# Attention with one product per head and sums turned to query rows, residual added on PE, statistics of x in one go

## The chip, the cores and the metric

The kernel runs on one core of a Trainium2 chip. A core has a matrix engine (PE, with weight loads shown apart as PEld), a vector engine (DVE), a scalar engine (ACT), a general one (POOL), and queues that start transfers (SP, and those of ACT and POOL). Each engine works through its own instructions in order and waits for semaphores that others raise. The metric is the device time of one launch in microseconds, the median of the runs.

## The reference, cut to what matters

For 32 sequences of 128 tokens with 128 features: a layer norm, cross attention to a context with 16 heads of 8 features, the residual, a second layer norm, a mixture of 8 experts of which each token takes 2, and the residual.

```python
x = x + attention(layernorm(x), ctx)
    # query = q @ w_q.T + b_q ; key, value likewise from ctx
    # scores = einsum('bhqd,bhkd->bhqk', query, key) * 8 ** -0.5, causal
    # attn = softmax(scores) ; out = einsum('bhqk,bhkd->bhqd', attn, value)
    # return out @ w_o.T + b_o
x = x + moe(layernorm(x))
    # logits = x @ gate_w.T ; top 2 of 8 ; probs = softmax(top values)
    # out = sum over e of combine[e] * ((silu(x @ wg.T) * (x @ wu.T)) @ wd.T)
```

## The kernel before, in words

The program is written engine by engine; every order is the order of the code, and every dependence is a semaphore. It has three stages.

**Set-up, to about 72 us.** Eight groups of four blocks (`project`) are normalised, turned, multiplied by the weights of q, k and v, split into high and low f16 halves and stacked into `qc` and `kc`; v goes to `v`. The layer norm's statistics (`moments`, `root`, `inverse_root`) come in parts by how x arrives: DVE takes mean and variance, ACT the square root, DVE four refining steps and `nm`. The part for blocks 16 to 31 is done while project 2 runs, and behind its root ACT loads the table that Exp needs. POOL meanwhile scales and splits the expert weights.

**The attention loop.** It has 64 rounds `u`, two for each block `b`, eight heads each. In round `u` PE makes masks and scores of round u + 1 (for the maxima) and the transposed scores of round `u`; DVE takes the negated maxima of round u + 1 (`maxima`); PE transposes them (the product with `negx`, into `M1`), ACT copies them to `negT`, PE subtracts them from the scores (`shift`), ACT takes the exponential into `pr`. Then PE multiplies with the values of round u - 1 (`pv`): for each of two slots four products with `vz`, which holds v spread over zeros, and four with `oz`, ones at the same places, so that numerators `NUM` and denominators `DEN` both come out with features on partitions, summed over all heads of a block. DVE takes the reciprocal of all of `DEN` (`invert`) and multiplies (`norm`) into `oT`; PE projects (`project_out`), ACT copies the result to `pj`, POOL adds it to x (`residual`). ACT's `spread` fills `vz` from `v` two blocks ahead.

Into the rounds the second stage is threaded by functions of the round (`u_project`, `u_add`, `u_moments`, ... `u_scatter`), with `aside` on each engine: second layer norm, gate logits, the choice of two experts, ranks, positions and, from round 51 on, the tables of tiles on DVE (`table`). POOL scatters the normalised rows to the experts' slots in memory.

**The feed-forward tiles.** 39 tiles of 256 tokens each, from about 243 us on; the first 16 still carry what is left of the second stage in their slots (`SLOT` and above). Each is read back, multiplied by gate and up weights, passed through silu, split, multiplied by the down weights, weighted and scattered. At the end the two results of each token are added to x and stored.

What sets the order around the change: PE in a round runs `aside(u)`, waits for the maxima of round `u` (`s_nm`), transposes them, makes masks and scores, shifts, and runs `pv(u - 1)`; DVE in a round runs `aside(u)`, in odd rounds `invert` and `norm`, then `maxima(u + 1)`; ACT copies `negT`, runs `aside(u)`, `spread` in even rounds, the exponential, and rows of the second norm.

## Time and profile before

| | us |
|---|---|
| median of 3 runs | 470.03 |
| lowest, highest | 467.55, 474.54 |
| profiled execution, its own time | 467.54 |
| its span | 465.7 |
| busy: PE, DVE, ACT, POOL | 376.2, 353.8, 293.9, 259.8 |
| first and last maxima reduction start | 72.1, 236.7 |

Busy shares are averages over the three stages. An engine's idle time counts only where another waits for it; the rows further down show the stretches in which that can be read.

### The profile page before, as it was taken

The numbers are of one execution on the slowest core, as the hardware profiler recorded it, in microseconds if no ns is written. First come the engines' busy times: TensorE is split into PE (matmuls) and PEld (weight loads), VectorE is DVE, ScalarE is ACT, GpSimd is POOL, SyncE is SP. The second block draws the span as 40 slices with busy tenths as digits, with TensorE's granted clock in tenths as the row PEclk, the third lists the DMA queues.
The fourth block names the chain that finished last, engine by engine and source line by source line (L and its number), as shares of the span: only waits on it lengthen the run. The fifth ranks groups of instructions, "written<-read, shape, count | busy, mean of one in ns | idle before, by whom it ended". The sixth has DMA issues, their size and how long they took to land.

```text
span 465.7 us, 18993 instructions
## 1 busy us (share of the span) xinstructions
PE 376.2 (81%) x7098; PEld 297.8 (64%) x7099; DVE 353.8 (76%) x821; ACT 293.9 (63%) x686; POOL 259.8 (56%) x374
## 2 busy tenths in 40 slices
PE   4585987999989999987878788789899899999500
PEld 2132445767768777776657677677788789899400
DVE  6896895788899898899976877777676666667236
ACT  3476875777986767766655574557667676766300
POOL 5798951215267685866563777677754435534400
PEclk9877995999999999999999999999999999999855
DMA  8576900000000011100500112222333212211078
GB/s 297 214 213 155 322 16 1 4 4 4 4 4 27 29 39 33 34 28 26 121 26 13 37 48 64 61 77 78 109 113 99 70 46 63 58 53 36 31 236 310
DMA packets 23502, 37.32 MB, mean 80 GB/s; under 512 B 3872, under 2 KB 14240, under 8 KB 23168
## 3 DMA queue, kind: packets, MB, share of 16 engines
q1 hardware_dynamic: 16192, 16.84, 12.1%
q0 software_dynamic: 6368, 17.90, 11.7%
q10 hardware_dynamic: 864, 1.48, 1.0%
q8 instruction: 56, 0.92, 0.8%
q14 instruction: 22, 0.18, 0.1%
HBM read 22.51 MB, written 14.78 MB: 80 GB/s over the span
## 4 chain that ended last, share of the span: by engine, by line
PE 39%; DVE 35%; ACT 10%; issue 8%; DMA 6%; SPq 1%; POOL 1%; ACTq 1%; DVEq 0%; POOLq 0%
DVE negx L1192 7%; DVE rden L1199 6%; DVE vz L1352 6%; PE M L703 5%; PE R L835 5%; PE R L821 4%; ACT pr L1057 4%; PE M L706 4%; PE R L823 3%; PE R L822 3%; DVE pr L1357 2%; DMA qc<-ys 2%; PE R L671 2%; DMA small<-in_small 2%; PE R L679 2%
## 5 line engine op out<-in xcount | busy, mean ns | idle before, releaser
L553 POOL DMA_INDIRECT ys<-kc,early x78 | 80.0, 1025 | 65.5 <-ACT kc L1064 47.2
L1192 DVE TENSOR_REDUCE negx<-R 128x8 bf16<-128x1024 f32 x64 | 78.0, 1219 | 16.1 <-PE R L679 15.4
L1057 ACT ACTIVATE pr<-vz 128x512 f16<-128x512 f32 x78 | 49.1, 630 | 59.8 <-DVE vz L1352 56.7
L1357 DVE TENSOR_TENSOR pr<-vz,pr 128x512 f16<-128x512 f32 x78 | 54.3, 696 | 42.7 <-ACT pr L1057 42.7
L545 POOL DMA_INDIRECT slots<-rows,posi x64 | 64.6, 1010 | 26.3 <-issue 16.8
L1036 ACT ACTIVATE pr<-R 128x1024 f32<-128x1024 f32 x64 | 65.6, 1024 | 19.0 <-PE R L689 16.6
L835 PE MATMUL R<-wdx,pr 128*128 x936 | 59.9, 221 | 8.0 <-DVE pr L1357 5.9
L703 PE MATMUL M<-pr,vz 128*32 128x128 f32 x1024 | 54.0, 282 | 11.8 <-DVE oT L1205 11.4
L1352 DVE SCALAR_TENSOR_TENSOR vz<-R,qc 128x512 f32<-128x512 f32 x78 | 53.7, 688 | 12.4 <-ACT qc L1052 10.0
L835 PEld LDWEIGHTS R<-wdx,pr 128*128 128x128 f16 x936 | 55.6, 99 | 11.2 <-issue 10.2
L706 PE MATMUL M<-pr,oz 128*32 128x128 f32 x1024 | 52.4, 275 | 0.0
L821 PE MATMUL R<-qc,wgh 128*128 128x256 f16 x156 | 42.8, 275 | 9.9 <-issue 8.0
L1052 ACT ACTIVATE qc<-R 128x512 f32<-128x512 f32 x78 | 45.9, 588 | 1.7 <-PE R L823 1.5
L823 PE MATMUL R<-qc,wgl 128*128 128x256 f16 x156 | 42.5, 273 | 0.0
L823 PE MATMUL R<-qc,wul 128*128 128x256 f16 x156 | 42.5, 273 | 0.0
L822 PE MATMUL R<-qc,wgh 128*128 128x256 f16 x156 | 42.5, 273 | 0.0
L822 PE MATMUL R<-qc,wuh 128*128 128x256 f16 x156 | 42.5, 273 | 0.0
L821 PE MATMUL R<-qc,wuh 128*128 128x256 f16 x156 | 42.5, 273 | 0.0
L703 PEld LDWEIGHTS M<-pr,vz 128*32 128x32 f32 x1024 | 25.7, 110 | 21.1 <-DVE oT L1205 16.9
L1027 ACT ACTIVATE negT<-M 128x128 bf16<-128x128 f32 x64 | 17.6, 276 | 30.2 <-PE M L780 29.9
L489 POOL TENSOR_TENSOR x<-pj,x 128x128 f32<-128x128 f32 x32 | 14.8, 462 | 34.0 <-ACT pj L1005 33.8
L1199 DVE RECIPROCAL rden<-M 128x128 f32<-128x128 f32 x32 | 30.6, 955 | 1.8 <-PE M L706 1.1
(194 smaller groups left out, 917.1 us busy)
## 6 DMA issues: line engine op xcount, KB each, us to landing
early<-slots SPq DMA_DIRECT2D x39, 132.0 KB, 2.4
qc<-ys SPq DMA_DIRECT2D x16, 256.0 KB, 4.8
slots<-wdx POOLq DMA_DIRECT2D x1, 2112.0 KB, 13.3
ctxT<-in_ctxT SPq DMA_DIRECT2D x8, 256.0 KB, 5.7
rows<-in_wgT POOLq DMA_DIRECT2D x4, 512.0 KB, 5.8
rows<-in_wuT POOLq DMA_DIRECT2D x4, 512.0 KB, 5.2
wdx<-in_wdT POOLq DMA_DIRECT2D x1, 2048.0 KB, 10.4
out<-x SPq DMA_DIRECT2D x8, 256.0 KB, 4.4
```

Source lines behind the costliest of these rows:

```text
L545: pool.indirect_dma_start(out=slots[:, :], out_offset=bass.IndirectOffsetOnAxis(ap=posi[:, ring, k, i:i + 1], axis=0), in_=rows[:, ring, i ...
L553: pool.indirect_dma_start(out=ys[:, :], out_offset=bass.IndirectOffsetOnAxis(ap=xt[:, ring, h, P:P + 1].bitcast(I32), axis=0), in_=yw[:, r ...
L703: pe.matmul(M0[32 * g:32 * g + 32, NUM], vz[:, b % VR, g, 32 * s:32 * s + 32], pr[:, half, 4 * i + g, :], start=(s == 0), stop=True, skip_ ...
L706: mm = pe.matmul(M0[32 * g:32 * g + 32, DEN], oz[:, s, :], pr[:, half, 4 * i + g, :], start=False, stop=True, skip_group_check=True)
L821: pe.matmul(dst, w_h, xth[:, par], start=True, stop=False)
L822: pe.matmul(dst, w_h, xtl[:, par], start=False, stop=False)
L823: mm = pe.matmul(dst, w_l, xth[:, par], start=False, stop=True)
L835: mm = pe.matmul(PT[:, par, th * P:th * P + P], h[:, 2 * par + c // 2, c % 2, th * P:th * P + P], w, start=(c + k + th == 0), stop=(c == F ...
L1036: act.activation(pr[:, u % 2, :, :].rearrange("p (k h) c -> p k (h c)", k=2), R[:, 2 * ((u + 2) % 3):2 * ((u + 2) % 3) + 2, :], ACT.Exp).t ...
L1057: act.activation(hidh[:, 2 * par + hf], hid[:, 2 * par + hf], ACT.Identity).then_inc(s_hh, 1)
L1192: dve.tensor_reduce(negx[:, half, 64 * half:64 * half + 64].rearrange("p (i w) -> p i w", i=2)[:, :, 0:HG], R[:, 2 * ((u + 2) % 3):2 * ((u ...
L1352: dve.scalar_tensor_tensor(hid[:, 2 * par + hf, :, :].rearrange("p c t -> p (c t)"), S[:, 2 + hf, :], HSCALE / WSCALE, sg[:, hf, :], ALU.m ...
```

## The change

Values: v is written once, by the copies that take it out of the matrix unit, into `va`, where each pair of heads has 27 columns: 8 features and a one, nine zeros, 8 features and a one. One product per head (`pv`) then brings out 8 numerators and the denominator in a window of 32 rows; the two halves of the heads go to two halves of 256 columns of `M0`, no longer summed. `spread`, `vz`, `oz` and the second four products of each slot are gone.

Turning: after a block's second half ACT copies these 256 columns (`copy_heads`, into `xs`), PE transposes them in two pieces (`turn_heads`), so that query rows are on partitions; DVE inverts 16 denominators per row and multiplies with them broadcast (`invert`, `norm`, into `ov`); PE transposes back (`turn_output`), ACT copies (into `oT`).

Residual: `project_out` adds a product of the identity with x's block; ACT writes the sum into x; POOL's `residual` is gone. The projection of a block comes one round later.

Order in a round: PE transposes the maxima behind the scores, and `shift` stands behind `pv`. DVE runs `invert` and `norm` ahead of `aside`.

Set-up: the statistics of blocks 8 to 31 are taken in one go before project 0, with one root and one set of steps; scaling of `wq` and `bqs` moves from DVE to ACT; ACT's table load for Exp comes ahead of project 1.

```diff
--- before
+++ after
@@ -31,7 +31,8 @@
 NU = 2 * NB
-VR = 4
+PW = 27
+BW = HU * PW
 TW = 256
@@ -47,7 +48,7 @@
 EARLY = 9
-RP = ((0, 4), (4, 8), (8, 16), (16, 32))
+RP = ((0, 4), (4, 8), (8, 32))
 XP = ((0, 4), (4, 8), (8, 16), (16, 24), (24, 32))
@@ -75,14 +76,14 @@
+def u_heads(b):
...
+    return 2 * b + 4 if b < NB - 1 else SLOT
...
 def u_project(b):
-    return 2 * b + 4 if b < NB - 1 else SLOT
...
-def u_add(b):
...
-    return 2 * b + 4 if b < NB - 1 else SLOT + 1
+    return 2 * b + 5 if b < NB - 1 else SLOT + 1
@@ -186,9 +187,9 @@
     kc = sb("kc", [P, HG, T], F16)
-    v = sb("v", [P, NB, P])
-    vz = sb("vz", [P, VR, HG, 160])
-    oz = sb("oz", [P, 4, 32])
+    va = sb("va", [P, NB * BW + 16])
+    xs = sb("xs", [P, 2 * P])
+    ov = sb("ov", [P, 2, P])
     wgh = sb("wgh", [P, E, FF], F16)
@@ -265,7 +265,8 @@
     stage = rows[:].rearrange("p r j k c -> p (r j k c)")[:, 0:2048].rearrange("p (n c) -> p n c", n=2)
-    hid = vz[:].rearrange("p n g w -> p (n g w)")[:, 0:2 * HU * P].rearrange("p (a c t) -> p a c t", a=4, c=2)
+    thirds = va[:, 0:NB * BW].rearrange("p (n i w) -> p n i w", i=3, w=DK + 1)
+    hid = va[:, 0:2 * HU * P].rearrange("p (a c t) -> p a c t", a=4, c=2)
     halves = pr[:].rearrange("p a h k -> p (a h k)").bitcast(F16).rearrange("p (w n c t) -> p w n c t", w=2, n=4, c=2)
@@ -298,7 +299,12 @@
     M1 = ctx.enter_context(nc.psum_tensor("M1", [P, 512], F32))
-    NUM, DEN = slice(0, P), slice(P, 2 * P)
+    turned_heads = M0[:, 2 * P:4 * P].rearrange("p (n r) -> p n r", r=32)
+    byhead = turned_heads[:, :, 0:18].rearrange("p n (i c) -> p n i c", c=9)
+    def turned_output(b):
...
+        return M1[:, PROJ:PROJ + P] if b < NB - 1 else M0[:, 2 * P:3 * P]
...
     MAXT, PROJ, RT, LOGI, RANK = 0, P, 2 * P, 3 * P, 3 * P + 4 * E
@@ -483,11 +486,6 @@
-        def residual(b):
...
-            pool.wait_ge(s_pjc, b + 1)
-            pool.tensor_tensor(x[:, b, :], pj[:, b % 2, :], x[:, b, :], ALU.add).then_inc(s_x2, 1)
...
         def inverse_root(q):
@@ -695,24 +691,37 @@
                 pe.wait_ge(s_bob, 1)
+                pe.wait_ge(s_v, NG)
+                pe.wait_ge(s_vzero, 3)
             pe.wait_ge(s_pr, u + 1)
-            pe.wait_ge(s_vz, b + 1)
+            after(pe, s_no, b)
             for i in range(2):
-                s = 2 * half + i
                 for g in range(HG):
-                    pe.matmul(M0[32 * g:32 * g + 32, NUM], vz[:, b % VR, g, 32 * s:32 * s + 32], pr[:, half, 4 * i + g, :],
-                              start=(s == 0), stop=True, skip_group_check=True)
-                for g in range(HG):
-                    mm = pe.matmul(M0[32 * g:32 * g + 32, DEN], oz[:, s, :], pr[:, half, 4 * i + g, :],
-                                   start=False, stop=True, skip_group_check=True)
+                    at = b * BW + (2 * g + half) * PW + 9 * i
+                    mm = pe.matmul(M0[32 * g:32 * g + 32, half * P:half * P + P], va[:, at:at + 32], pr[:, half, 4 * i + g, :],
+                                   start=(i == 0), stop=True, skip_group_check=True)
             mm.then_inc(s_pv, 1)
+        def turn_heads(b):
...
+            pe.wait_ge(s_xc, b + 1)
+            for half in range(2):
+                mm = pe.transpose(turned_heads.rearrange("p (g h) r -> p g h r", h=2)[:, :, half, :],
+                                  xs[:, half * P:half * P + P], identf)
+            mm.then_inc(s_y2, 1)
...
+        def turn_output(b):
...
+            pe.wait_ge(s_no, b + 1)
+            pe.transpose(turned_output(b), ov[:, b % 2, :], identf).then_inc(s_ot, 1)
...
         def project_out(b):
-            pe.wait_ge(s_no, b + 1)
+            pe.wait_ge(s_otc, b + 1)
             if b == 0:
...
             pe.matmul(M1[:, PROJ:PROJ + P], onesb, bobr[:], start=True, stop=False)
+            pe.matmul(M1[:, PROJ:PROJ + P], identf, x[:, b, :], start=False, stop=False)
             pe.matmul(M1[:, PROJ:PROJ + P], oT[:, b % 2, :], wo, start=False, stop=True).then_inc(s_pj, 1)
@@ -738,10 +747,13 @@
             after(pe, s_mTc, min(u, NU))
-            after(pe, s_pjc, before(u, u_project, NB))
+            after(pe, s_x2, before(u, u_project, NB))
+            after(pe, s_otc, before(u, u_heads, NB))
             after(pe, s_rTc, before(u, u_turn, NB))
...
             after(pe, s_rkc, before(u, u_rank, NQ))
+            for b in due(u, u_heads, NB):
+                turn_output(b)
             for b in due(u, u_project, NB):
@@ -777,8 +791,6 @@
                 pe.wait_ge(s_nm, u + 1)
-                pe.matmul(M1[:, MAXT:MAXT + P], negx[:, u % 2, :], identb, start=True, stop=True).then_inc(s_mT, 1)
...
             if u == 0:
@@ -799,11 +811,13 @@
             if u < NU:
+                pe.matmul(M1[:, MAXT:MAXT + P], negx[:, u % 2, :], identb, start=True, stop=True).then_inc(s_mT, 1)
+            if u >= 1:
+                pv(u - 1)
+            if u < NU:
                 shift(u)
...
-            if u >= 1:
-                after(pe, s_no, (u - 1) // 2)
-                pv(u - 1)
+            if u >= 2 and u % 2 == 0:
+                turn_heads((u - 2) // 2)
@@ -886,7 +900,7 @@
         def root(p):
-            act.wait_ge(s_var, (1, 2, 3, 5)[p])
+            act.wait_ge(s_var, (1, 2, 5)[p])
             act.activation(sd[:, RP[p][0]:RP[p][1]], mv[:, RP[p][0]:RP[p][1], 1], ACT.Sqrt,
@@ -910,7 +924,8 @@
             act.wait_ge(s_kv, i + 1)
-            act.activation(v[:, i * GB:i * GB + GB, :], M1[:].rearrange("p (b d) -> p b d", b=GB), ACT.Identity).then_inc(s_v, 1)
+            act.activation(thirds[:, i * GB * HU:(i + 1) * GB * HU, 0:3:2, 0:DK], M1[:].rearrange("p (n i d) -> p n i d", i=2, d=DK),
+                           ACT.Identity).then_inc(s_v, 1)
@@ -934,6 +949,9 @@
         act.wait_ge(s_w, 16)
+        act.activation(bqs[:], bias[:, 0:1], ACT.Identity, scale=SCORE_SCALE)
+        act.wait_ge(s_w2, 16)
+        act.activation(wq, wq, ACT.Identity, scale=SCORE_SCALE).then_inc(s_set, 1)
         keys(0)
@@ -950,10 +968,8 @@
         act.activation(scratch[:], identf, ACT.Identity, scale=bias[:, 3:4]).then_inc(s_prep, 1)
+        act.activation(warm[:], eps[:], ACT.Exp)
         project(1)
-        root(3)
-        act.activation(warm[:], eps[:], ACT.Exp)
-        act.wait_ge(s_stat, 4)
         project(2)
@@ -962,13 +978,11 @@
         stacked(NG - 1, 1)
-        act.wait_ge(s_v, NG)
...
-        def spread(b):
...
-            after(act, s_pv, 2 * (b - VR) + 2)
-            act.activation(vz[:, b % VR].rearrange("p g (s w) -> p g s w", w=40)[:, :, :, 0:DK],
-                           v[:, b, :].rearrange("p (g s d) -> p g s d", g=HG, s=4), ACT.Identity).then_inc(s_vz, 1)
+        def copy_heads(b):
...
+            act.wait_ge(s_pv, 2 * b + 2)
+            after(act, s_y2, b)
+            act.activation(xs[:], M0[:, 0:2 * P], ACT.Identity).then_inc(s_xc, 1)
@@ -1000,9 +1016,11 @@
                 act.wait_ge(s_rk, q + 1)
+            for b in headed:
+                after(act, s_pj, b - 1)
+                act.activation(oT[:, b % 2, :], turned_output(b), ACT.Identity).then_inc(s_otc, 1)
             for b in projected:
-                after(act, s_x2, b - 1)
-                act.activation(pj[:, b % 2, :], M1[:, PROJ:PROJ + P], ACT.Identity).then_inc(s_pjc, 1)
+                act.activation(x[:, b, :], M1[:, PROJ:PROJ + P], ACT.Identity).then_inc(s_x2, 1)
             for b in turned:
@@ -1018,19 +1036,16 @@
-        act.wait_ge(s_vzero, 1)
-        for b in range(VR):
-            spread(b)
         act.wait_ge(s_wd, 16)
...
             aside(u)
-            if u % 2 == 0 and VR <= u // 2 + 2 < NB:
-                spread(u // 2 + 2)
             for q in due(u, u_count, NQ):
...
                 act.activation(edif[:], dif[:], ACT.Exp).then_inc(s_ed, 1)
+            if u >= 2 and u % 2 == 0:
+                copy_heads((u - 2) // 2)
             act.wait_ge(s_sh, u + 1)
@@ -1126,7 +1142,8 @@
             dve.wait_ge(s_kv, i + 1)
-            dve.tensor_copy(v[:, bass.ds(i * GB, GB), :], M1[:].rearrange("p (b d) -> p b d", b=GB)).then_inc(s_v, 1)
+            dve.tensor_copy(thirds[:, bass.ds(i * (GB * HU), GB * HU), 0:3:2, 0:DK], M1[:].rearrange("p (n i d) -> p n i d", i=2, d=DK)
+                            ).then_inc(s_v, 1)
@@ -1157,27 +1174,23 @@
-        dve.memset(vz[:], 0.0).then_inc(s_vzero, 1)
+        dve.memset(thirds[:, :, 1, :], 0.0).then_inc(s_vzero, 1)
+        dve.memset(thirds[:, :, 0:3:2, DK], 1.0).then_inc(s_vzero, 1)
         moments(0)
         inverse_root(0)
-        dve.wait_ge(s_w2, 16)
-        dve.wait_ge(s_w, 16)
-        dve.tensor_scalar(bqs[:], bias[:, 0:1], SCORE_SCALE, None, ALU.mult).then_inc(s_st, 1)
-        steps[0] += 1
-        dve.wait_ge(s_st, steps[0])
-        dve.tensor_scalar(wq, wq, SCORE_SCALE, None, ALU.mult).then_inc(s_set, 1)
+        moments(1)
+        dve.wait_ge(s_set, 1)
         keys(0)
-        moments(1)
         turned(0)
...
         moments(2)
+        moments(3)
+        moments(4)
         project(0, first=True, root=2)
-        moments(3)
         project(1)
-        moments(4)
-        project(2, root=3)
+        project(2)
         with dve.Fori(3, NG - 1) as i:
@@ -1195,14 +1208,16 @@
-            dve.wait_ge(s_pv, 2 * b + 2)
-            dve.reciprocal(rden[:], M0[:, DEN]).then_inc(s_rd, 1)
+            dve.wait_ge(s_y2, b + 1)
+            dve.reciprocal(rden[:].rearrange("p (n i) -> p n i", i=2), byhead[:, :, :, DK]).then_inc(s_rd, 1)
...
             dve.wait_ge(s_rd, b + 1)
-            after(dve, s_pj, b - 1)
-            dve.tensor_tensor(oT[:, b % 2, :], M0[:, NUM], rden[:], ALU.mult).then_inc(s_no, 1)
+            after(dve, s_ot, b - 1)
+            dve.tensor_tensor(ov[:, b % 2, :].rearrange("p (n i d) -> p n i d", i=2, d=DK), byhead[:, :, :, 0:DK],
+                              rden[:].rearrange("p (n i) -> p n i", i=2).unsqueeze(3).to_broadcast([P, HU, 2, DK]),
+                              ALU.mult).then_inc(s_no, 1)
@@ -1335,10 +1350,10 @@
         for u in range(NU):
-            aside(u)
             if u % 2 == 1 and u >= 3:
...
                 norm((u - 3) // 2)
+            aside(u)
             if u + 1 < NU:
...
```

PE where a block has ended, before (the end of an odd round and the begin of the next; `first` holds the identity, `second` the weights of the projection, `tables` masks and ones):

```order
L689 MATMUL R<-negT,tables 128x128 x8
L703 MATMUL M<-pr,vz 32x128 x4
L706 MATMUL M<-pr,oz 32x128 x4
L703 MATMUL M<-pr,vz 32x128 x4
L706 MATMUL M<-pr,oz 32x128 x4
L715 MATMUL M<-bobr,tables 128x128
L716 MATMUL M<-second,oT 128x128
L780 MATMUL M<-tables,negx 128x128
L671 MATMUL R<-tables 128x4x32 x16
```

and with the change:

```order
L675 MATMUL R<-qc,kc 128x128
L814 MATMUL M<-tables,negx 128x128
L701 MATMUL M<-pr,va 32x128 x8
L685 MATMUL R<-negT,tables 128x128 x8
L709 MATMUL M<-first,xs 128x4x32 x2
L723 MATMUL M<-bobr,tables 128x128
L724 MATMUL M<-x,first 128x128
L725 MATMUL M<-second,oT 128x128
L667 MATMUL R<-tables 128x4x32 x16
```

The shift (`negT`) has moved behind the value products, the transposed maxima (`negx`) behind the scores; two transpositions (`xs`) and a product with x stand before the next masks, and half of the value products are gone.

DVE in the set-up, from the low half of q of group 0 on, before:

```order
L1141 SCALAR_TENSOR_TENSOR early<-R,bqs,early 128x512
L1111 BN_STATS stats<-x 128x6 x8
L1114 BN_AGGR mv<-stats 128x2 x8
L1137 COPY early<-R 128x512
L1121 RECIPROCAL rstd<-sd 128x8
L1122 SCALAR_TENSOR_TENSOR nr<-mv,rstd 128x8
L1123 SCALAR_TENSOR_TENSOR nr<-nr,rstd 128x8
```

and with the change:

```order
L1158 SCALAR_TENSOR_TENSOR early<-R,bqs,early 128x512
L1127 BN_STATS stats<-x 128x6 x8
L1130 BN_AGGR mv<-stats 128x2 x8
L1127 BN_STATS stats<-x 128x6 x8
L1130 BN_AGGR mv<-stats 128x2 x8
L1127 BN_STATS stats<-x 128x6 x8
L1130 BN_AGGR mv<-stats 128x2 x8
L1154 COPY early<-R 128x512
L1137 RECIPROCAL rstd<-sd 128x24
L1138 SCALAR_TENSOR_TENSOR nr<-mv,rstd 128x24
L1139 SCALAR_TENSOR_TENSOR nr<-nr,rstd 128x24
```

Two more groups of statistics stand before the copy of the transposed blocks; later ones, of projects 1 and 2, are gone.

## Rows read from the trace of the kernel before

**Rows 1.** The page's first line.

```profile
span 465.7 us, 18993 instructions
```

**Rows 2.** Windows: length, busy time (count) by engine, granted clock, DMA share, GB/s.

```profile
72.00:93.50 21.50, 17.99 (x526) 13.91 (x526) 13.73 (x17) 12.78 (x28) 3.18 (x4) 0.78 0.01 3
133.30:193.60 60.30, 56.27 (x1833) 45.39 (x1833) 55.10 (x139) 44.60 (x115) 40.52 (x81) 1.00 0.09 29
193.60:240.00 46.40, 37.40 (x1206) 30.22 (x1206) 42.99 (x126) 29.88 (x75) 30.14 (x62) 1.00 0.20 52
```

**Rows 3.** The maxima's line: count, ns min/median/max, first and last start, form.

```profile
L1192 DVE TENSOR_REDUCE negx<-R x64: 1210/1216/1226, 72.1 to 236.7; 128x8 bf16<-128x1024 f32 x64
```

**Rows 4.** Timeline of DVE: start us, length us, engine, line, operation [idle before it].

```profile
151.04 1.23 DVE L1192 TENSOR_REDUCE negx<-R 128x8 bf16<-128x1024 f32 x1
152.19 0.96 DVE L1199 RECIPROCAL rden<-M 128x128 f32<-128x128 f32 x1
153.18 0.29 DVE L1205 TENSOR_TENSOR oT<-M,rden 128x128 f32<-128x128 f32 x1
153.39 1.21 DVE L1192 TENSOR_REDUCE negx<-R 128x8 bf16<-128x1024 f32 x1
155.71 1.23 DVE L1192 TENSOR_REDUCE negx<-R 128x8 bf16<-128x1024 f32 x1 [0.69 <-PE R L679]
...
193.64 1.21 DVE L1192 TENSOR_REDUCE negx<-R 128x8 bf16<-128x1024 f32 x1
```

**Rows 5.** Timeline of PE in the same pair of rounds.

```profile
152.41 0.22 PE L780 MATMUL M<-tables,negx 128*128 128x128 bf16 x1 [0.29 <-DVE negx L1192]
152.56 0.40 PE L671 MATMUL R<-tables 32*128 32x128 bf16 x16
...
153.02 0.39 PE L689 MATMUL R<-negT,tables 32*128 32x128 bf16 x8
153.53 0.43 PE L703 MATMUL M<-pr,vz 128*32 128x128 f32 x8
153.77 0.40 PE L706 MATMUL M<-pr,oz 128*32 128x128 f32 x8
...
154.54 0.23 PE L715 MATMUL M<-bobr,tables 128*128 128x128 bf16 x1
154.61 0.44 PE L716 MATMUL M<-second,oT 128*128 128x128 f32 x2
154.89 0.22 PE L780 MATMUL M<-tables,negx 128*128 128x128 bf16 x1
```

**Rows 6.** Timeline of ACT in the same pair of rounds.

```profile
155.14 0.28 ACT L1027 ACTIVATE negT<-M 128x128 bf16<-128x128 f32 x1 [0.18 <-PE M L780]
...
155.93 1.02 ACT L1036 ACTIVATE pr<-R 128x1024 f32<-128x1024 f32 x1
```

**Rows 7.** The set-up: the line of nm, then the timeline.

```profile
L1125 DVE SCALAR_TENSOR_TENSOR nm<-mv,rstd x4: 164/170/2436, 7.3 to 39.8; 128x4 f32<-128x4 f32 x2, 128x8 f32<-128x8 f32 x1, 128x16 f32<-128x16 f32 x1
...
22.15 0.60 ACT L913 ACTIVATE v<-M 128x512 f32<-128x512 f32 x1 [5.11 <-DVE nm L1125]
...
33.52 1.64 DVE L1111 BATCH_NORM_STATS2 stats<-x 128x6 f32<-128x128 f32 x8
...
35.19 0.64 DVE L1114 BATCH_NORM_AGGREGATE mv<-stats 128x2 f32<-128x6 f32 x8
...
36.19 1.28 ACT L955 ACT_TABLE_LOAD   x1
37.48 0.20 ACT L955 ACTIVATE warm<-eps 128x1 f32<-128x1 f32 x1
...
40.69 0.60 PE L628 MATMUL R<-early,stackq 32*128 32x512 f16 x2 [4.99 <-ACT kc L918]
...
51.52 0.88 PE L628 MATMUL R<-early,stackk 32*128 32x512 f16 x4 [0.38 <-DVE qc L1146]
...
53.98 0.40 PE L628 MATMUL R<-early,stackq 32*128 32x512 f16 x4
```

More of the change, by code:

```diff
@@ L222, in build @@
         pr = sb("pr", [P, 2, HU, P])
-        rden = sb("rden", [P, P])
+        rden = sb("rden", [P, H])
         oT = sb("oT", [P, 2, P])
@@ L418, in _ @@
             pool.memset(scale[:], WSCALE)
-            pool.memset(oz[:], 0.0).then_inc(s_setq, 1)
-            pool.wait_ge(s_setq, 3)
-            for s in range(4):
-                ins = pool.memset(oz[:, s, DK * s:DK * s + DK], 1.0)
-            ins.then_inc(s_setq, 1)
+            pool.memset(va[:, NB * BW:], 0.0).then_inc(s_vzero, 1)
             pool.memset(pre[:], 0.0)
@@ L572, in _ @@
                             scatter(q, i)
-                for b in due(u, u_add, NB):
-                    residual(b)
                 for j in due(u, u_result, EARLY):
@@ L755, in turn_tile @@
                 pe.wait_ge(s_xt[ring], count)
+                if isinstance(j, int) and j == 2:
+                    pe.wait_ge(s_otc, NB)
                 after(pe, s_th, j)
@@ L760, in turn_tile @@
                 mm.then_inc(s_tT, 1)
-            pe.wait_ge(s_setq, 4)
+            pe.wait_ge(s_setq, 2)
             pe.wait_ge(s_cst, 16)
@@ L991, in aside @@
             def aside(u):
[L993 to L994 removed]
+                headed, projected, turned, logit, ranked = (
+                    due(u, u_heads, NB), due(u, u_project, NB), due(u, u_turn, NB), due(u, u_logits, NB), due(u, u_rank, NQ))
+                for b in headed:
+                    act.wait_ge(s_ot, b + 1)
                 for b in projected:
@@ L1002, in aside @@
                     act.wait_ge(s_rk, q + 1)
+                for b in headed:
+                    after(act, s_pj, b - 1)
+                    act.activation(oT[:, b % 2, :], turned_output(b), ACT.Identity).then_inc(s_otc, 1)
                 for b in projected:
-                    after(act, s_x2, b - 1)
-                    act.activation(pj[:, b % 2, :], M1[:, PROJ:PROJ + P], ACT.Identity).then_inc(s_pjc, 1)
+                    act.activation(x[:, b, :], M1[:, PROJ:PROJ + P], ACT.Identity).then_inc(s_x2, 1)
                 for b in turned:
@@ L1085, in _ @@
             aside(NU)
+            copy_heads(NB - 1)
             rows_of(NU)
```

12 lines of the change are left out of this document (5 added, 7 removed).

## The prediction, made before the changed kernel had run

> **What bounds the kernel now.** I read the page first, then the stages with the windows view, then one steady stretch of the attention loop on the timeline of each engine, then the set-up. The profiled execution took 467.5 us, its span 465.7 [rows 1], 2.5 us under the median of the runs, 470.0.
>
> The attention loop has 64 rounds (two per block), one maxima reduction on DVE in each: 1.216 us apiece, the first starting at 72.1 us and the last at 236.7 [rows 3]. The reduction of round 48 starts at 193.64 [rows 4]. So the first 24 pairs of rounds take (193.64 - 72.1) / 24 = 5.06 us each, and the last 15 intervals (236.7 - 193.64) / 7.5 = 5.74 us per pair. The windows show who is busy: from 133.3 to 193.6 us PE and DVE are both above 90% (56.3 and 55.1 of 60.3 us); after it DVE has 43.0 of 46.4 us and PE 37.4 [rows 2]: there DVE alone is the limit, since the expert tables are worked out on it.
>
> One pair is laid open in rows 4 and 5. DVE: maxima at 151.04, reciprocal at 152.19 (0.96), normalising product at 153.18 (0.29), maxima at 153.39, maxima at 155.71. The pair is 155.71 - 151.04 = 4.67 us, so 0.39 of the mean of 5.06 are small operations that overflow the gap between two reductions. The gap exists because the next maxima need the next scores, and PE begins these only after the previous maxima: it is a ring of PE and DVE. PE: transposed maxima 152.41, masks 152.56, shift 153.02, the four groups of value products from 153.53, projection 154.54, next transposed maxima 154.89. The ring without anything else is: 0.67 from masks to the next maxima (maxima at 155.71, less 0.15 that the transposed maxima take from 152.41 to 152.56 and counted from 154.89), 1.22 of maxima, 0.14 back to PE (maxima end at 152.27, PE at 152.41).
>
> **The change, part by part.** Everything is worked out against the profiled 467.5 us.
>
> *DVE in the loop.* The reciprocal goes from 128 to 16 columns. A small DVE operation takes 0.17 (median of the 4- to 16-column steps) [rows 7], so 0.96 becomes about 0.19 (bounds 0.17 and 0.29, the price of the 128-column product): 0.77 us less per block. The product stays 128 columns, 0.29. It now runs ahead of the statistics.
>
> *PE in the loop.* Half of the value products go: four groups from 153.53 to 154.54 are 1.0 us, so 0.5 us less per round, 1.0 per pair [rows 5]. Added per block: two transposes of the copied heads, one of the normalised output, one identity product of x. No transposition alone stands in this loop; the nearest row is the f32 product of the projection, two passes from 154.61 to 154.89, 0.14 a pass. I take 0.14 a transposition and 0.28 for the identity product, 0.70 in all (bounds: 0.4, if a transposition costs what a pass of bf16 does, 0.07; 1.1, if a transposition too needs two passes). Net PE saves 0.3 us of about 4.6 per pair.
>
> *ACT.* It loses the spread of v (hidden anyway) and the copy of the projection becomes the write into x, at the same price. It gains the copy of heads, 256 columns: between the 0.28 of 128 columns [rows 6] and the 0.60 of 512 [rows 7], on the line 0.38; and the copy of the transposed output, 0.28. With two exponentials of 1.02 it stays under 4 us per pair. The residual leaves POOL, which nobody waited for in the ring; that counts as zero, and the cover is DVE's ring.
>
> *The new chain.* In a round that ends a block, PE must now get value products out, wait for ACT's copy, turn it, project the block before, and only then start the next masks. From the masks: 0.46 of issue to the point of the shift (152.56 to 153.02), 0.15 transposed maxima, 0.50 value products, 0.2 until the last result (a row of 0.40 against an issue of 0.24), 0.1 to ACT, copy 0.38, 0.1 back, transposes 0.28, projection 0.35 as now (154.54 to 154.89) plus 0.28: 2.80 us. The other round is the bare ring, 0.67 + 1.22 + 0.14 = 2.03. A pair is 4.83. That is longer than the clean 4.67; but while PE goes through the 2.80, DVE's content of such a round (now 155.71 - 153.39 = 2.32 and the overflow of 0.39, so 2.7) lies beside it and no longer adds. I leave 0.04 for what still does: 4.87 instead of 5.06 on 24 pairs, **-4.6 us** (bounds 4.45 with cheap transposes and hops, 5.3 with dear ones: -14 to +6).
>
> *The last 8 pairs.* DVE-bound: 0.77 less each is -6.2, of which I give back 0.7 for the new chain: **-5.5 us** (-3 to -8).
>
> *The order inside a round.* The shift now stands behind the value products of the round before, and these wait for its exponential. The new loop is exponential 1.02, 0.1, value products 0.50, shift issue and last result 0.39, 0.1, so 2.1 us; with the head copy in place of the shift 1.02 + 0.1 + 0.7 + 0.1 + 0.38 = 2.3 [rows 5, 6]. Both are under 2.43, half of the pair: nothing on the path, with little to spare.
>
> *Set-up.* Now a root, four small steps and a table load for the last 16 blocks sit in the middle of project 2: PE stands 4.99 us until ACT's kc [rows 7]. In the undisturbed steps PE goes from one stack to the next in 53.98 - 51.52 = 2.46 us. All of x's statistics are now taken before the first project: two more groups of 1.64 + 0.64 us (less their overlap, 4.45 together) stand in front of its transposition copy. But in the present profile the last of the steps behind it, nm, took 2.44 us where the median is 0.17, and ACT waited 5.11 us for it, to 22.15 [rows 7]. If that step is held again, the new chain reaches the same point 4.45 us later; if it is not, 4.45 - 2.27 = 2.2 later; I take 2.5, since the step moves away from what held it. The stall of 4.99 goes. And the two groups' 4.45 us no longer stand between DVE's copies in projects 1 and 2; part of that lay beside PE and ACT, I take 2.0 as gained (bounds 0 and 4.45). The wq scaling on ACT lies beside PE's first products: zero, its cover being the wait for them. The table load for Exp, 1.28 [rows 7], moves to a place where kc is waited for, but 1.3 us of it replaces DVE's 2.3 us of statistics there: zero. Sum 2.5 - 5.0 - 2.0 = **-4.5 us** (-7 to 0).
>
> The row of the load shows 1.28 us from 36.19, and ACT's next instruction ran straight behind it. The Trainium skill (ScalarE: Activation LUTs, section What ACT_TABLE_LOAD costs) adds a drain of about 1.38 us to each switch, 2.66 in all; by that the switch on its new place would cost 1.4 us more and the total would be 1.4 higher.
>
> **Sum:** -4.6 - 5.5 - 4.5 = -14.6, so 467.5 becomes 452.9 in a profile like this one. The median of the runs stands up to 2.5 above; I say **454 us**. The feed-forward stage and the ends of the kernel I take as unchanged.
>
> **Rivals.**
>
> *DVE was the limit everywhere.* Then each of 32 pairs gives its 0.77, 24.6 us, and with the set-up's 4.5 the time is 438 to 440. For it: DVE is above 90% in all the loop. Against: PE is as busy, and the added chain is longer than the bare ring. 0.15.
>
> *The new chain eats the gain.* If each of the three hops costs 0.14 and more, and the head copy queues behind the two other copies on ACT (0.17 to 0.28 each), the 2.80 is 3.2 and a pair 5.23: 24 x 0.17 = +4; the tail gives -4, the set-up -2.5. About 465, no change to be told. For it: the two loops above have only 0.1 to 0.3 of room. Against: the ACT queue is half empty. 0.22.
>
> *The clock falls.* PE now has a pause of 0.6 us in every pair, waiting for the copied heads. In the first 21.5 us of the loop, behind a pause, the granted clock was 0.78, against 1.00 after it [rows 2], so some of that time ran at 1.2 and not 2.4 GHz. PE's issue on the path, some 2.3 us in the ending round and 0.5 in the other, would double: +2.8 per pair. It decides from (14.6 + 9.4) / 2.8, 9 pairs of 32, on; with half of the pairs at 1.2 GHz the time is 453 + 45 = 498. Against: with PE busy 37.4 of 46.4 us in the last stretch the clock stayed 1.00. 0.05.
>
> *The single go costs more than the stall that it removes:* later x or a held step, set-up +2 and the loop as forecast: 460. 0.08.
>
> **How the numbers follow.** My forecast has 0.50, the rivals 0.15, 0.22, 0.05, 0.08. 2% of 470.0 is 9.4 us, about what can be told from no change: faster is under 460.6. That is the forecast, the first rival, and some of the second and fourth: 0.74. No change: 0.19. Slower than 479.4: the clock, and 0.02 for a serial loop worse than worked out: 0.07. The range of 8 in 10 goes from 441, near the first rival, to 465, the second.
>
> **What would show it.** In the profile after: the reciprocal near 0.19 us; half as many value product records; pairs of 4.8 to 4.9 us up to round 48 and about 5.0 behind it, ending rounds 2.8 and others 2.05; idle before the transposes of heads, released by ACT's copy; the first maxima near 67.5 us and no idle stretch of 5 us on PE in the set-up; feed-forward of the same length. It would be wrong if the shift is found waiting for the exponential in most rounds, if value products wait for the normalising step, if the granted clock in the loop is under 1.00, or if statistics wait for x.

## The result, and the profile after

The changed kernel took 465.25 us (median of 20 runs), the kernel before 468.15 on the same occasion: a ratio of 0.9931, 95% interval 0.9907 to 0.9955. Run once more on another chip it took 467.16 against 467.83, 0.9999 (0.9962 to 1.0036). So the change is worth between nothing and 0.9%. The forecast was 454 us, 3.4% less; the measured time lies just above the range of 441 to 465. Ratios leave out the few runs over 1.5% above the fastest of their kernel, so they differ a little from the quotient of the medians.

The page after, its first line and the busy times (engine, us, share of the span, instructions):

```profile
span 462.5 us, 17382 instructions
PE 382.9 (83%) x6234; PEld 290.3 (63%) x6235; DVE 325.8 (70%) x815; ACT 301.1 (65%) x719; POOL 247.2 (53%) x338
```

DVE fell by 28 us, from 353.8; PE rose by 6.7, from 376.2, with fewer instructions. Stage by stage, worked out from the starts of the 64 maxima reductions and of DVE's first product of hidden features in the feed-forward stage (before, first profile after, second profile after):

| us | before | after | again |
|---|---|---|---|
| start of the first maxima | 72.1 | 68.7 | 68.0 |
| rounds 0 to 8 | 21.4 | 19.7 | 19.7 |
| rounds 8 to 48 (20 pairs) | 100.1 | 103.3 | 103.3 |
| rounds 48 to 63 | 43.1 | 40.3 | 40.3 |
| to the first hidden product | 8.3 | 8.1 | 9.6 |
| from there to the end | 220.7 | 222.5 | 221.7 |

The set-up and the last eight blocks gave some, the main part of the loop took 3.2 us back. There the intervals between maxima (us, eight rounds each, the first from round 8, the second from round 32) were:

```
before  2.31 2.46 2.31 2.46 2.68 2.31 2.32 2.99 | 2.32 3.04 2.56 2.46 2.75 2.33 2.34 2.43
after   1.95 2.94 1.95 2.94 1.95 2.93 1.95 2.94 | 1.95 3.09 2.34 3.13 2.40 2.90 2.35 2.58
```

The clean pair is 1.95 + 2.94 = 4.89 (forecast 2.03 + 2.80 = 4.83; before, 2.31 + 2.46 = 4.77). Once the second norm and the choice of experts are threaded in, the pair is 5.19 (mean of the second line's four; before, 5.06), and not 4.87. Over all 20 pairs the mean is 5.16, before 5.00.

What answers to [rows 4] and [rows 5], in the timelines of the kernel after: DVE and then PE, a long round from its masks at 151.55 to the next at 154.64 (start us, length us, what; idle before it):

```profile
147.59 1.22 DVE L1205 TENSOR_REDUCE negx<-R 128x8 bf16<-128x1024 f32 x1
149.01 0.26 DVE L1212 RECIPROCAL rden<-M 128x16 f32<-128x16 f32 x1 [0.20 <-PE M L709]
149.30 0.29 DVE L1218 TENSOR_TENSOR ov<-M,rden 128x128 f32<-128x128 f32 x1
...
153.98 0.26 DVE L1212 RECIPROCAL rden<-M 128x16 f32<-128x16 f32 x1 [0.53 <-PE M L709]
```

```profile
151.17 0.33 PE L716 MATMUL M<-first,ov 128*128 128x128 f32 x1
151.55 0.40 PE L667 MATMUL R<-tables 32*128 32x128 bf16 x16
...
152.11 0.23 PE L814 MATMUL M<-tables,negx 128*128 128x128 bf16 x1
152.35 0.64 PE L701 MATMUL M<-pr,va 128*32 128x128 f32 x16
153.01 0.40 PE L685 MATMUL R<-negT,tables 32*128 32x128 bf16 x8
153.50 0.44 PE L709 MATMUL M<-first,xs 128*128 128x128 f32 x2
153.82 0.22 PE L723 MATMUL M<-bobr,tables 128*128 128x128 bf16 x1
153.88 0.44 PE L724 MATMUL M<-x,first 128*128 128x128 f32 x2
154.15 0.39 PE L725 MATMUL M<-second,oT 128*128 128x128 f32 x2
154.38 0.27 PE L731 MATMUL M<-first,rows 128*128 128x128 f32 x1
154.49 0.18 PE L743 MATMUL M<-pre,tables 128*128 128x32 bf16 x1
...
154.64 0.40 PE L667 MATMUL R<-tables 32*128 32x128 bf16 x16
```

DVE now waits, 0.53 us for the turned heads; PE's turned rows and ranks (154.38 to 154.64) stand in the same queue as everything else. PE is not without pauses: its value products stand 0.24 us behind the transposed maxima, and the heads 0.49 behind the shift, where 0.16 and 0.33 are the spacings without a wait.

The chain of what waited for what shows them, here through one clean pair of the changed kernel, from masks to the masks two rounds on (start us, length us, what):

```profile
92.71 0.34 PE R L667 x16
...
93.43 0.58 PE M L701 x16
94.01 0.35 PE R L685 x8
...
94.38 1.03 ACT pr L1051
...
95.45 0.69 PE M L701 x16
...
96.17 0.39 ACT xs L985
...
96.60 0.44 PE M L709 x2
...
97.60 0.16 PE R L667
```

There is no piece of DVE in it. The pair is one loop of PE and ACT: scores, value products, shift, one whole exponential, the value products that need it, the copy of the heads, their turning, the projection. Before, a clean pair went through the reciprocal and the normalising product, on which the next value products wait (the 0.29 us at 153.53 in [rows 5]). The same chain over the whole span, by engine, before and then after:

```profile
PE 39%; DVE 35%; ACT 10%; issue 8%; DMA 6%; SPq 1%; POOL 1%; ACTq 1%; DVEq 0%; POOLq 0%
PE 48%; ACT 17%; DVE 13%; issue 13%; DMA 4%; POOL 4%; SPq 1%; ACTq 0%; POOLq 0%; DVEq 0%
```

Windows of 70 us in the loop (length, busy PE, PEld, DVE, ACT, POOL with counts, clock), the kernel before and then the kernel after:

```profile
120.00:190.00 70.00, 65.57 (x2140) 52.90 (x2138) 63.32 (x155) 53.43 (x140) 44.19 (x92) 1.00 0.08 24
```

```profile
120.00:190.00 70.00, 65.74 (x1695) 47.86 (x1696) 53.48 (x163) 54.11 (x145) 39.57 (x82) 1.00 0.08 25
```

PE is busy 94% of the time in both, DVE fell from 90% to 76%. Counted per pair over rounds 8 to 48, DVE's busy time went from 4.46 to 3.80 us, PE's from 4.64 to 4.86 and ACT's from 3.80 to 4.04. The change moved work off DVE but none off PE, and PE was as full.

### The profile page after: what moved, and what is told of

It reads as the page before. It is cut to its first block, busy times and chain, and to the rows that moved or that the text cites. A ratio compares the mean times of both kernels' runs of the same rounds, so it can differ in the third digit from the quotient of the medians.

```text
span 462.5 us, 17382 instructions
## 1 busy us (share of the span) xinstructions
PE 382.9 (83%) x6234; PEld 290.3 (63%) x6235; DVE 325.8 (70%) x815; ACT 301.1 (65%) x719; POOL 247.2 (53%) x338
## 4 chain that ended last, share of the span: by engine, by line
PE 48%; ACT 17%; DVE 13%; issue 13%; DMA 4%; POOL 4%; SPq 1%; ACTq 0%; POOLq 0%; DVEq 0%
PE R L849 7%; PE R L835 5%; PE M L701 5%; PE R L837 4%; PE R L836 4%; DVE va L1367 4%; PE R L667 3%; ACT pr L1051 3%; PE M L709 3%; DMA qc<-ys 3%; ACT pr L1072 2%; PE R L685 2%; ACT xs L985 2%; PE R L675 2%; POOL slots L543 2%
## 5 line engine op out<-in xcount | busy, mean ns | idle before, releaser
L551 POOL DMA_INDIRECT ys<-kc,early x78 | 81.6, 1046 | 63.6 <-ACT kc L1079 46.9
L1072 ACT ACTIVATE pr<-va 128x512 f16<-128x512 f32 x78 | 49.1, 630 | 58.8 <-DVE va L1367 56.8
L1372 DVE TENSOR_TENSOR pr<-va,pr 128x512 f16<-128x512 f32 x78 | 54.1, 694 | 42.8 <-ACT pr L1072 42.8
L1367 DVE SCALAR_TENSOR_TENSOR va<-R,qc 128x512 f32<-128x512 f32 x78 | 53.7, 688 | 14.8 <-ACT qc L1067 10.5
L835 PE MATMUL R<-qc,wgh 128*128 128x256 f16 x156 | 43.1, 276 | 10.1 <-issue 8.6
L701 PE MATMUL M<-pr,va 128*32 128x128 f32 x1024 | 41.7, 281 | 1.8 <-ACT pr L1051 0.9
L486 POOL TENSOR_TENSOR wdx<-wdx 128x512 f16<-128x512 f32 x8 | 9.3, 1157 | 48.2 <-ACT wdx L995 48.2
L667 PE MATMUL R<-tables 32*128 32x128 bf16 x1024 | 27.2, 221 | 3.6 <-DVE negx L1205 3.1
L701 PEld LDWEIGHTS M<-pr,va 128*32 128x32 f32 x1024 | 24.4, 110 | 7.2 <-ACT pr L1051 3.8
L685 PE MATMUL R<-negT,tables 32*128 32x128 bf16 x512 | 25.7, 219 | 1.7 <-ACT negT L1042 1.4
```

Source lines behind the costliest of these rows:

```text
L551: pool.indirect_dma_start(out=ys[:, :], out_offset=bass.IndirectOffsetOnAxis(ap=xt[:, ring, h, P:P + 1].bitcast(I32), axis=0), in_=yw[:, r ...
L701: mm = pe.matmul(M0[32 * g:32 * g + 32, half * P:half * P + P], va[:, at:at + 32], pr[:, half, 4 * i + g, :], start=(i == 0), stop=True, s ...
L835: pe.matmul(dst, w_h, xth[:, par], start=True, stop=False)
L1072: act.activation(hidh[:, 2 * par + hf], hid[:, 2 * par + hf], ACT.Identity).then_inc(s_hh, 1)
L1367: dve.scalar_tensor_tensor(hid[:, 2 * par + hf, :, :].rearrange("p c t -> p (c t)"), S[:, 2 + hf, :], HSCALE / WSCALE, sg[:, hf, :], ALU.m ...
L1372: dve.tensor_tensor(hidl[:, 2 * par + hf], hid[:, 2 * par + hf], hidh[:, 2 * par + hf], ALU.subtract).then_inc(s_hl, 1)
```

## The experiments

Figures of a run against the kernel before are ratios of runs on one chip, with their 95% interval. "Rounds 8 to 63" is the distance of those two maxima in the profile: 143.2 us before, 143.6 and 143.5 after.

**e4: how much DVE's relief was worth.** In the kernel before, with the rest of the reciprocals left at one, so the denominators are wrong:

```diff
-                dve.reciprocal(rden[:], M0[:, DEN])
+                dve.reciprocal(rden[:, 0:16], M0[:, P:P + 16])
```

> The kernel before with a reciprocal of 16 columns in place of 128 (the normalising product then uses ones for the rest, so the attention output is not the reference's); nothing else differs. It measures what DVE's 0.77 us per block were worth by themselves. If DVE set the loop everywhere: 32 x 0.77 = 24 us less. If it did only in the last 8 blocks and the ring of PE and DVE set the rest: the short rounds' surplus of 0.15 in 24 pairs and 0.77 in 8, about 8 to 12 us less.

0.9767 (0.9687 to 0.9846). Rounds 8 to 63 took 136.1 us, 7.1 less: 2.9 in the 20 pairs to round 48 (0.14 each, of 0.7 us taken off DVE) and 4.2 in the last 15 intervals (some 0.55 per pair). The 8 to 12 us were right, the 24 were not: DVE was not the limit by itself. In a clean pair the reciprocal's 0.7 us gave 0.30 (4.77 to about 4.47), then PE's own work and the maxima set the rounds.

**e10: how much PE's relief was worth.** In the kernel before:

```diff
-            pool.memset(oz[:], 0.0).then_inc(s_setq, 1)
+            pool.memset(oz[:], 1.0).then_inc(s_setq, 1)
-                    for g in range(HG):
+                    for g in range(HG if i else 0):
```

> The kernel before with half of the ones products left out (one of the two slots of each round, so the denominators are not the reference's): a quarter of the value products, 0.24 us of PE per round. It tells what relief of PE was worth there, beside e4, which tells DVE's (8.9 us less in the loop). If DVE's content set the pair: 0 to 2 us less. If PE and DVE formed one ring, in which PE's work after the scores delays the next masks only in rounds with a projection: 3 to 8 us less. If PE alone: 0.48 x 32 = 15 less.

0.9903 (0.9859 to 0.9947). Clean pairs 4.43 us against 4.77, rounds 8 to 48 in 95.8 us, 4.3 less; rounds 48 to 63 in 44.6, 1.5 more than before. From round 48 on most maxima stand directly behind DVE's own work. So to round 48 PE and DVE formed one ring, in which 0.48 us of PE per pair gave 0.22 and 0.7 of DVE 0.14; behind it DVE alone was the limit, and relief of PE gave nothing.

**e8: does DVE still matter after the change.** The normalising product is done twice, the first time into a spare tile.

```diff
+                dve.tensor_tensor(scratch[:].rearrange("p (n i d) -> p n i d", i=2, d=DK), byhead[:, :, :, 0:DK],
+                                  rden[:]...to_broadcast([P, HU, 2, DK]), ALU.mult)
```

> The changed kernel with the normalising product of DVE done twice in each block (0.29 us more, the first result thrown away into a spare tile). If PE's serial chain sets the long round and DVE has room in it: clean pairs stay at 4.89 and the total changes by less than 3 us. Rival, DVE still sets the loop: 0.25 x 32 = 8 us more.

0.9965 (0.9924 to 1.0006), clean pairs still 4.89, rounds 8 to 63 in 143.2 us. The extra 0.29 us per block cost nothing: DVE's normalisation has left the path. It lies in the long rounds, where DVE waits; what more work in the short rounds would cost is not tested, and behind round 48 many maxima still stand directly behind DVE's tables.

**e2: is it the wait for the copied heads.** PE does the next round's small work before it turns them.

```diff
+                if u % 2 == 0 or u < 3:
+                    aside(u)
...
                 if u >= 2 and u % 2 == 0:
+                    if u < NU:
+                        aside(u + 1)
                     turn_heads((u - 2) // 2)
```

> The changed kernel, in which PE at the end of a round that closes a block first does the next round's small work (projection, turned rows, logits, ranks) and only then turns the copied heads. Theory of the serial PE chain: PE stood about 0.5 us in each of 32 long rounds for ACT's copy and then did 0.6 to 0.9 us of such work, which can cover the wait; a long round falls from 2.94 to about 2.5 to 2.6 us, 10 us less in all (455). Rival, that DVE sets the long round: maxima wait for the inversion and the normalising product, which now come later; no change or slower.

0.9996 (0.9951 to 1.0041), no gain: 455 us was wrong. The clean long round became 2.85 us, with no wait for the copied heads in it:

```profile
94.42 0.40 PE L667 MATMUL R<-tables 32*128 32x128 bf16 x16
...
94.98 0.23 PE L815 MATMUL M<-tables,negx 128*128 128x128 bf16 x1
95.35 0.65 PE L701 MATMUL M<-pr,va 128*32 128x128 f32 x16
96.04 0.40 PE L685 MATMUL R<-negT,tables 32*128 32x128 bf16 x8
...
96.74 0.39 PE L725 MATMUL M<-second,oT 128*128 128x128 f32 x2
96.96 0.38 PE L709 MATMUL M<-first,xs 128*128 128x128 f32 x2
97.27 0.40 PE L667 MATMUL R<-tables 32*128 32x128 bf16 x16
```

It is not PE's own work alone. The value products start 0.37 us behind the transposed maxima, where 0.16 is the spacing without a wait, and the shift 0.69 behind them in place of 0.58: PE waits for the exponential and for the copied maxima. In the changed kernel these two waits were 0.14 and 0.11 and that for the heads 0.13, 0.38 in all; e2 took the third away and the first grew to 0.21. So this run shows that the wait for the heads alone was worth under 0.1 us net; it leaves the loop through ACT as it was. And the inversion now comes behind: some pairs rose to 1.95 + 3.4.

**e3: the identity product and POOL.** The residual as it was before the change.

```diff
-                pe.matmul(M1[:, PROJ:PROJ + P], identf, x[:, b, :], start=False, stop=False)
-                    act.activation(x[:, b, :], M1[:, PROJ:PROJ + P], ACT.Identity).then_inc(s_x2, 1)
+                    act.activation(pj[:, b % 2, :], M1[:, PROJ:PROJ + P], ACT.Identity).then_inc(s_pjc, 1)
...
+                pool.tensor_tensor(x[:, b, :], pj[:, b % 2, :], x[:, b, :], ALU.add).then_inc(s_x2, 1)
```

> The changed kernel with the residual as it was: no product of the identity with x, ACT copies the projection out and POOL adds it to x. Serial PE chain: two passes of 0.14 us leave the long round, so 0.27 x 32 = 8 to 9 us less. Rival (PE has slack in the long round): no change. A third: POOL's addition makes the statistics late and the kernel slower.

1.0245 (1.0127 to 1.0362), slower. Both of the expectations are in it. The clean long round fell from 2.94 to 2.71, the 0.23 of the identity product. But the projection of a block now comes a round later than before, and POOL reaches its addition behind scattering; the timeline of DVE:

```profile
154.28 1.23 DVE L1214 TENSOR_REDUCE negx<-R 128x8 bf16<-128x1024 f32 x1 [0.24 <-PE R L684]
158.23 0.29 DVE L1236 BATCH_NORM_STATS2 st<-x 128x6 f32<-128x128 f32 x1 [2.73 <-POOL x L494]
```

DVE stood 2.73 us for x, 15.8 in 11 such waits in all. The granted clock was lower too, 0.85 in the window 120 to 190, in which PE was busy 62.5 of 70 us.

**e5 and e6: the residual on DVE, which has room.** Blocks 0 to 29; e6 has e2's order as well. In both, ACT's copy of the projection into x goes too, the projection stands behind the turned rows, logits and ranks, and the transposed maxima wait for DVE's addition.

```diff
-                pe.matmul(M1[:, PROJ:PROJ + P], identf, x[:, b, :], start=False, stop=False)
+                if b >= NB - 2:
+                    pe.matmul(M1[:, PROJ:PROJ + P], identf, x[:, b, :], start=False, stop=False)
...
+                dve.wait_ge(s_pj, b + 1)
+                dve.tensor_tensor(x[:, b, :], M1[:, PROJ:PROJ + P], x[:, b, :], ALU.add).then_inc(s_x2, 1)
```

> The changed kernel with the residual of blocks 0 to 29 done by DVE, which adds x to the projection as it reads it from PSUM, ahead of the second norm's statistics; no product of the identity, no copy by ACT, nothing on POOL. Theory of the serial PE chain: 0.27 us of identity product leave each long round, and DVE has room for a 0.29 us addition there, as its next maxima wait for the scores anyway: clean pairs fall from 4.89 to 4.65, 6 to 8 us less than the changed kernel. Rival (DVE, or the wait of PE's next product into the same bank for the addition, sets the round): same time or slower than the changed kernel.

> The same with the small work of the next round moved ahead of the turning of the heads, as in e2. There PE had no idle left in the clean long round (2.85 us all issued), so PE's own work was the limit; without the identity product the round should be 2.85 - 0.27 = 2.6, clean pairs 4.6, and the wait of about 0.5 us for the copied heads is used where rounds carry more: 455 to 460 us. Rival: the inversion, coming later, holds the value products and the maxima in rounds with choices and weights (pairs of 3.4 as in e2), no better than e5.

e5: 0.9859 (0.9819 to 0.9900), 461.3 us, clean pairs 1.95 + 2.81 = 4.76, rounds 8 to 63 in 139.5 us. e6: 0.9834 (0.9792 to 0.9877), 459.7 us, clean pairs 2.00 + 2.67 = 4.67, rounds 8 to 63 in 138.0. The clean pairs were expected at 4.65 and 4.6: in e5 the value products now stand 0.40 behind the transposed maxima, 0.10 more than in the changed kernel. Taking the identity product from PE pays; its clean share is the 0.23 of e3, while in e5 and e6 a copy by ACT went with it, and the two are not told apart. e6 beats both kernels; it is the changed kernel with the residual where there was room.

**e7: the order inside a round.** The shift again ahead of the value products.

```diff
                 if u < NU:
                     shift(u)
                 if u >= 1:
                     pv(u - 1)
```

> The changed kernel with the shift again ahead of the value products of the round before. If the new order is what makes room (the copy of the maxima's transposition is hidden behind the value products), the short round loses some 0.3 us of PE waiting for ACT's copy and the long one gets the head copy 0.4 us later: 10 to 20 us slower than the changed kernel. Rival: the serial loop exponential, value products, shift was the price of the new order, then this is faster by up to 5 us.

522 to 582 us in its four runs, far slower than either expectation. Its window in the loop:

```profile
120.00:190.00 70.00, 60.77 (x943) 42.43 (x947) 28.72 (x69) 33.85 (x83) 14.89 (x33) 0.50 0.01 3
```

In this profiled run (572.6 us) the granted clock was 0.50 from about 80 to 299 us, rounds 4 to 49: 1.2 and not 2.4 GHz, with clean pairs of 3.59 + 5.44 = 9.03 us. With this order PE waits in every round for ACT's copy of the maxima (0.37 us). The fall itself is no property of e7: at the start of the loop the clock falls in the changed kernel too, and comes back. Windows there, the changed kernel and then e7:

```profile
70.00:80.00 10.00, 8.94 (x227) 6.12 (x231) 5.43 (x6) 5.67 (x11) 0.84 (x1) 0.72 0.01 2
80.00:90.00 10.00, 9.51 (x267) 6.66 (x263) 6.70 (x12) 7.58 (x17) 1.47 (x2) 1.00 0.02 6
```

```profile
60.00:80.00 20.00, 15.67 (x217) 9.10 (x216) 14.60 (x21) 10.92 (x21) 6.50 (x11) 0.84 0.00 1
80.00:100.00 20.00, 17.01 (x267) 11.09 (x264) 7.18 (x13) 9.11 (x18) 2.30 (x2) 0.50 0.01 2
```

PE was busy 95% of the window in which the clock was back at 1.00, and 85% of e7's first window at 0.50. In round 50, still in the loop, e7 comes back too:

```profile
300.00:340.00 40.00, 31.99 (x824) 23.17 (x816) 29.76 (x109) 25.31 (x69) 21.17 (x41) 1.00 0.20 54
```

Here the price of the order can be read at 2.4 GHz. From the maxima of round 51 to those of round 61, e7 takes 31.1 us (301.2 to 332.3) and the changed kernel 26.3 (199.0 to 225.3), both at 1.00: 0.95 us more per pair. In these 40 us PE stood 13 times 0.37 us for the copied maxima and 6 times 0.52 for the copied heads. Over 32 pairs that is about 30 us, an estimate, where 10 to 20 were expected; the rest of the 108 us between the two profiled runs would be the clock's. What lets the clock come back within ten microseconds in one order, and only after some 220 us in the other, no run shows; the four runs differ in it, from a mean granted clock of 0.74 in the slowest to 0.89 in the fastest (522 us).

**e1 and e9: set-up and loop apart.** e1 is the kernel before with only the new set-up, e9 the changed kernel with the old one; the edits are those of the change (`RP`, `root`, `moments`, the scaling of `wq`, the place of the table load).

> The kernel before with only the set-up of the change (statistics of blocks 8 to 31 in one go, scaling of wq on ACT, table load ahead of project 1). My theory after the result: the set-up gave its 3.4 us (first maxima from 72.1 to about 68.7) and the loop gave nearly nothing, so this kernel alone should show the same first maxima and 2 to 3.5 us less in all. Rival, that the set-up's gain depends on the new values' layout or is eaten later: first maxima above 70 or the total unchanged.

> The changed kernel with the set-up of the kernel before: the new values, turning, residual and round order alone. Theory: the loop gave nothing between rounds 8 and 63 (143.2 us before, 143.6 after), the set-up gave what there is: 0.997 to 1.001 of the kernel before. Rival: the loop did give 1 to 2 us and e1's 0.997 is noise: 0.993 to 0.996.

> The changed kernel once more, beside the next two on one chip, so that they can be compared. 0.990 to 0.996 of the kernel before, as measured; in its profile clean pairs of 4.89 us, first maxima at 68.5 to 70, rounds 8 to 63 in 143 to 144 us. If the first eight rounds (19.7 us in the one profile so far, 22.1 in that of e8) depend on when the clock rises, they differ again here, and the rest does not.

e1: 0.9970 (0.9933 to 1.0006). e9: 1.0015 (0.9963 to 1.0066). The changed kernel beside e9: 0.9999, where 0.990 to 0.996 was expected. No interval excludes no change. e1's 1.4 us are less than the 2 to 3.5 expected, e9 lies just above its 0.997 to 1.001, and it does not reach the 0.993 to 0.996 of the rival; so far the totals agree with the theory that the set-up gave what there is, without proving it. The stages say more: the first maxima started, with the old set-up, at 72.1, 70.5, 70.8 and 71.5 us (before, e4, e9, e10), with the new at 68.7, 68.0, 69.6, 69.9, 69.3, 69.7, 69.6 and 69.5 (e7 aside, 71.6): on average 71.2 and 69.3, a gain of 1.9 us. Rounds 0 to 8 vary, from 19.7 to 23.4 us in profiles of the new loop and from 19.6 to 21.4 in those of the old, so the 1.7 us that the table shows there cannot be put down to the change.

## Why the prediction was wrong, point by point

- **"lies beside it and no longer adds", 0.04 for what still does**: this is the step that failed. The prediction took the overflow of 0.39 us per pair for DVE's and let it vanish behind PE's longer chain. It did not vanish: over rounds 8 to 48 the pair is 5.16 us against 4.89 clean, 0.27 in place of 0.04 (0.30 in the rounds of the second line above). What overflows is PE's own rows, logits and ranks, which stand in the chain itself; the spacings in the twenty pairs give them 0.29 us per pair. I had added up PE's chain without PE's small work. Here in a short round, the turned output, the rows, the logits and the next masks:

```profile
156.42 0.30 PE L716 MATMUL M<-first,ov 128*128 128x128 f32 x1
156.56 0.27 PE L731 MATMUL M<-first,rows 128*128 128x128 f32 x1
156.67 0.29 PE L737 MATMUL M<-second,ctxT 128*128 128x8 f32 x2
156.89 0.40 PE L667 MATMUL R<-tables 32*128 32x128 bf16 x16
```

  In 24 pairs the 0.23 missing are 5.5 us, half of the 11 by which the time was off. On these pairs -4.6 was forecast; rounds 8 to 48 gave +3.2.
- **PE in the loop**, "Net PE saves 0.3 us of about 4.6 per pair": wrong as well. Per round the value products went from 1.01 us (153.53 to 154.54 in [rows 5]) to 0.58 (150.26 to 150.84 after), a saving of 0.43 where I had 0.5. The transposes cost what was forecast, 0.42 for three: 0.28 to 0.32 for the two of the heads (153.50 to 153.82) and 0.14 for the third (156.42 to 156.56). The identity product was 0.27, as said. And behind the scores the transposed maxima start 0.56 after the masks, where masks and scores were issued in 0.46, 0.1 more in each round. Sum -0.86 + 0.32 + 0.14 + 0.27 + 0.2 = about +0.1: PE got no less work, and it was already the fullest engine. Its busy time per pair says +0.22.
- **The new chain**, 2.80 and 2.03 us: measured 2.94 and 1.95, the pair 4.89 for 4.83. The number is near, and in part by luck. From the masks to the end of the value products 1.11 was forecast and 1.55 measured (0.56 + 0.30 + 0.69, with two waits for ACT); from there to the turning 0.78 was forecast and 0.46 measured, as the copy of the heads runs beside the shift. The sizes of ACT's copies were right (0.38 and 0.28).
- **The order inside a round**, "nothing on the path, with little to spare": wrong. The chain of the clean pair goes through one whole exponential and the copy of the heads, 1.03 + 0.39 us of ACT, and not through the maxima. Both loops were compared with half of a pair, but the two rounds of a pair are not alike. "The ACT queue is half empty" does not hold either: ACT is busy 4.04 of 5.16 us, and in the clean long round it goes without a pause, from 89.49 to 91.66 us, from the exponential over another stage's work (0.62) and the two other copies to that of the heads. That ACT sets part of the pair is read from the chain; no run took work from ACT alone.
- **The last 8 pairs**, -5.5: measured -2.8. e4 shows that DVE's relief alone is worth 4.2 there, so the price of 0.77 per block was too high (it gave 0.55; the reciprocal took 0.26 us and not 0.19), and the longer chain took a further 1.4.
- **Set-up**, -4.5: 3.4 in the profile, 1.9 on the average of the profiles. The stall of 4.99 us went. The delay ahead of it was 3.6 us and not 2.5 (ACT goes on at 25.72, after 22.15 in [rows 7]), because a step was held again, which I had called a bound:

```profile
22.98 0.29 DVE L1137 RECIPROCAL rstd<-sd 128x24 f32<-128x24 f32 x1
23.31 1.73 DVE L1138 SCALAR_TENSOR_TENSOR nr<-mv,rstd 128x24 f32<-128x24 f32 x1
25.07 0.18 DVE L1139 SCALAR_TENSOR_TENSOR nr<-nr,rstd 128x24 f32<-128x24 f32 x1
```

  It ended, at 25.04, as POOL's product of two tiles did at 24.99, which ran beside it. In the second profile of the changed kernel other steps were held, for 1.03 and 1.99 us, and each ended 0.04 us behind an operation of POOL (at 23.00 and 25.24). POOL's in the first profile:

```profile
22.87 2.12 POOL L453 TENSOR_TENSOR wgl<-rows,wgh 128x1024 f16<-128x1024 f32 x1
```

  The Trainium skill (GPSIMD Engine Reference, section 1, Specifications) says that POOL shares its way to SBUF with DVE, with contention for DVE instructions with two SBUF inputs. By that rule, which fits these rows (the step has two inputs in SBUF, and ended 0.05 us after POOL's product; no run moved POOL's work away), such a step in front of all of project 0 is a place where POOL's splitting of weights can hold the whole kernel.
- **The table load**, zero: 1.28 us at 30.56, and ACT's next instruction at 31.86, straight behind it. By the drain of about 1.38 us that the Trainium skill (ScalarE: Activation LUTs, section What ACT_TABLE_LOAD costs) adds, it would have begun at some 33.2, an estimate; the measurement decides.

```profile
30.56 1.28 ACT L971 ACT_TABLE_LOAD   x1
31.86 0.20 ACT L971 ACTIVATE warm<-eps 128x1 f32<-128x1 f32 x1
```

- **The rivals.** The second, "the new chain eats the gain", about 465 us at 0.22, is what happened in its total. Half of its reason did too: the head copy queues behind the two other copies on ACT (152.69, 152.85 and 153.06 us in the round shown). But the pair reached 5.16 to 5.19, not 5.23, through PE's small work and the loop over the exponential, and not through dearer hops. The first is refuted by e4. The fall of the clock did not come in the changed kernel (1.00 in the window); e7 shows that it stood one reordering away, at 9 us per pair.
- **The feed-forward stage** was taken as unchanged. It was 1.8 and 1.0 us longer in the two profiles, in e5 220.5 in all, 0.2 shorter than before. I have no cause for it; in the kernels with the old loop it also ran from 220.7 to 221.8 us (before, e1, e4, e10).

## What to carry to other kernels

When two engines hand work back and forth and both are over 90% busy, taking work from one gives a fraction (here a fifth of DVE's saving, under half of PE's) until the other is relieved too; write down the net work of each, the small threaded operations included, before summing a chain. Sum the chain through a whole period of the loop, over every engine: two loops that each seem shorter than half a period can still meet in its longer half. Work that replaces a long vector operation by transposes and identity products is paid on the matrix engine, and on the engine that copies between them. Put an addition on the engine that the change has just emptied.
